# GNN stack, layers 0 and 1: two waits placed in front of GpSimd's indirect DMAs of the node stage

**Trace summary.** How to read it: one execution, slowest core, us unless ns; L and a number is a source line. 1 busy time by engine, 2 the same in 40 slices (tenths; PEclk the granted TensorE clock), 3 DMA queues, 4 the chain that set the end, 5 groups by cost and what they waited for, 6 DMA issues and landing times. The chain is left out here.

```text
span 5679.4 us, 83389 instructions
## 1 busy us (share of the span) xinstructions
PE 4772.0 (84%) x20419; PEld 2940.9 (52%) x20419; DVE 4088.3 (72%) x7765; ACT 3393.1 (60%) x8245; POOL 4169.0 (73%) x4026
## 2 busy tenths in 40 slices
PE   7999999999999989999999899999979964333332
PEld 4666666666666534444444377767656642222221
DVE  5666666666666648888888799999977756555555
ACT  5777777777777744444444377777756533333333
POOL 7777777777777667766666188888877767777777
PEclk9999999999999999999999899999966655555555
DMA  4444444444444436555555499999966643223222
GB/s 117 130 123 124 126 129 127 127 123 123 123 124 124 128 95 197 165 167 167 167 161 163 139 374 395 396 385 378 372 201 189 183 126 91 82 81 83 81 82 66
DMA packets 471013, 955.82 MB, mean 168 GB/s; under 512 B 118094, under 2 KB 187770, under 8 KB 470808
## 3 DMA queue, kind: packets, MB, share of 16 engines
q1 hardware_dynamic: 365448, 802.80, 42.5%
q0 software_dynamic: 100352, 149.23, 10.8%
q10 hardware_dynamic: 5008, 1.60, 0.1%
HBM read 571.40 MB, written 387.38 MB: 169 GB/s over the span
## 5 line engine op out<-in xcount | busy, mean ns | idle before, releaser
L146 POOL DMA_INDIRECT ring_rows<-t_rows,home_cols x784 | 783.6, 999 | 374.8 <-issue 216.1
L829 DVE TENSOR_TENSOR p_r<-p_s,p_r 128x512 f32<-128x512 f32 x588 | 403.0, 686 | 290.2 <-ACT p_s L762 270.4
L762 ACT ACTIVATE p_s<-p_ps,cols 128x512 f32<-128x512 f32 x588 | 404.2, 687 | 315.6 <-PE p_ps L704 206.2
L146 POOL DMA_INDIRECT u_rows<-t_rows,home_cols x392 | 401.2, 1024 | 143.2 <-issue 119.1
L146 POOL DMA_INDIRECT p_xs<-in_x,src_cols x392 | 410.9, 1048 | 122.0 <-issue 119.1
L639 POOL DMA_INDIRECT home<-edge_row_cols,scatter_cols x392 | 398.0, 1015 | 130.3 <-issue 119.1
L146 POOL DMA_INDIRECT p_xd<-in_x,dst_cols x392 | 403.6, 1030 | 108.7 <-issue 107.5
L153 POOL DMA_INDIRECT out<-u_res,scatter_cols x392 | 392.5, 1001 | 119.4 <-issue 116.7
L1067 POOL DMA_INDIRECT home_cols<-home,src_cols x380 | 379.4, 999 | 115.7 <-issue 115.7
L1159 ACT ACTIVATE q_s<-q_ps,cols 128x512 f32<-128x512 f32 x294 | 202.0, 687 | 385.9 <-PE q_ps L1136 352.2
L186 PE MATMUL u_ps_s<-ident,u_weighted 128*128 128x128 f32 x392 | 108.7, 433 | 360.5 <-DVE u_weighted L1927 360.3
(11 more groups left out here) (289 smaller groups left out, 14174.5 us busy)
## 6 DMA issues: line engine op xcount, KB each, us to landing
p_x<-in_x SPq DMA_DIRECT2D x98, 512.0 KB, 5.0
t_rows<-p_o SPq DMA_DIRECT2D x98, 512.0 KB, 4.2
hT<-p_r SPq DMA_DIRECT2D x98, 512.0 KB
q_hn<-hT SPq DMA_DIRECT2D x98, 512.0 KB, 4.0
r_h<-hT SPq DMA_DIRECT2D x98, 512.0 KB
r_x<-t_rows SPq DMA_DIRECT2D x98, 512.0 KB
t_rows<-r_y SPq DMA_DIRECT2D x98, 512.0 KB, 7.2
t_rows<-r_x SPq DMA_DIRECT2D x98, 512.0 KB, 6.0
```

The lines of the kernel that those rows point to most:

```text
L146: nc.gpsimd.indirect_dma_start(out=rows[:, j, :], out_offset=None, in_=table, in_offset=bass.IndirectOffsetOnAxis(ap=idx[:, j:j + 1], axis ...
L762: nc.scalar.activation(act_out[i][:, :], flat(bank_r), ACT.Silu, bias=col(LS0 + i)).then_inc(r_act[i], 1)
L829: nc.vector.tensor_tensor(hs[i + 1][:, n.of(4 if i == 2 else 2), :], act_out[i][:, :], hs[i][:, n.of(2), :], ALU.add).then_inc(r_added[i], 1)
```

**Old kernel.**

| | us |
|---|---|
| median of three runs (5676.52 to 5682.16) | 5678.45 |
| the profiled execution, its own time | 5681.17 |
| its span in the trace | 5679.4 |
| busy over the span: TensorE, VectorE, ScalarE, GpSimd | 4772.0, 4088.3, 3393.1, 4169.0 |
| 98 map scatters of four (L639), first start to last start | 30.1 to 1953.0 |
| `p_rs` (L649), first start to last start | 45.6 to 1993.8 |

**Reference program.**

```python
# layer 0
diff = x[dst] - x[src]
max_diff = segment_max(diff, dst)            # 0 where a node has no edge
x = layernorm(x + relu(concatenate([x, max_diff], 1) @ W + b))
# layer 1, the part of a node without edges
x = swish(x @ lin_W.T + lin_b)
h = concatenate([swish(lin1(root1(x))), swish(lin2(root2(x)))], 1) @ cat_W.T + cat_b + x
for i in range(3):
    h = swish(h @ lins_W[i].T + lins_b[i]) + h
```

**Patch.** The issuing of the map scatters becomes a helper, and two waits are added. The gathers of source rows of iteration e come after `active` has reached 2e-4 (the activation that ends the even step of pair e-1), and the scatters after `counted` has reached 3e-2 (the statistics of the odd node step of pair e-1). The order of GpSimd's instructions stays as it was.

```diff
+            def map_rows(e, tiles):
+                for j in tiles:
+                    k = e * G + j
+                    nc.gpsimd.indirect_dma_start(
+                        out=tab["home"], out_offset=bass.IndirectOffsetOnAxis(ap=s["scat"][:, k:k + 1], axis=0),
+                        in_=s["at"][:, k:k + 1], in_offset=None, bounds_check=NB * BLK - 1,
+                        oob_is_err=False).then_inc(mapped, DMA)
+
...
                 e = t
                 if live(e, EB):
+                    after(pool, active, 2 * e - 4)
                     after(pool, s_turned, e - 1)
                     if e >= 1:
                         gather(nc, xs[:, e % 2], a["x"], s["src"][:, e * G:(e + 1) * G], xs_in[e % 2])
-                    for j in range(G):
-                        k = e * G + j
-                        nc.gpsimd.indirect_dma_start(
-                            out=tab["home"], out_offset=bass.IndirectOffsetOnAxis(ap=s["scat"][:, k:k + 1], axis=0),
-                            in_=s["at"][:, k:k + 1], in_offset=None, bounds_check=NB * BLK - 1,
-                            oob_is_err=False).then_inc(mapped, DMA)
+                    after(pool, counted, 3 * e - 2)
+                    map_rows(e, range(G))
                 q = Turn(0, t - 1, 1 << 16)
                 if q.live(QB):
                     lo, hi = batch(q)
                     pool.wait_ge(guarded, q.b + 1)
```

**Effect.** New time over old: 1.0084, so slower.

| | before | after |
|---|---|---|
| median (range), us | 5678.91 (5676.52 to 5684.34) | 5725.53 (5720.38 to 5738.44) |
| ratio to before, 95% interval | | 1.0084 (1.0073 to 1.0095) |
| span of the profiled execution, us | 5679.4 | 5719.7 |
| last `p_rs` starts at, us | 1993.85 | 2040.06 |

What follows compares the result with a forecast made beforehand. The prediction took TensorE to bound the stage, with the steady pace kept. It summed 5678.45 us plus about 2 us, for the first pairs' guessed loss, to 5680 us, with a range of 5673 to 5696 us.

Steps and rivals of the forecast that it cites:

- TensorE bounds the stage, and a later GpSimd costs only what reaches TensorE: Stage from 1000 to 1900 us: TensorE busy 900.00 of 900 us, GpSimd 671.12, so an earlier GpSimd cannot shorten it.
- The source gathers shift by about 1.0 us and end together with the statistics: GpSimd's four source gathers: start moves from 1007.40 to 1008.44, they take 5.42 us and end near 1013.86, statistics at 1013.87.
- The pow is 0.2 to 0.5 us late: GpSimd's pow in each pair: reached near 1019.1 instead of waiting for `p_guard` until 1018.90, with VectorE late as well.
- The sum itself: GpSimd before its pow: four scatters of 5.07 us, released by statistics ending at 1013.87, bring it there near 1019.1.
- 0.69 us of slack: VectorE to TensorE: residual add ends at 1005.03, weight load starts at 1005.72; slack said to exceed the pow's delay.
- The first pairs: Thinly filled pairs at the stage's start: a guessed loss of 0 to 4 us.
- The way to a slower kernel: GpSimd's longer issues make the pow 0.85 us late, 0.16 over the slack, in 98 pairs: 16 us, 5694 us; chance 0.22.

**Why the prediction was wrong.**

The main cause of the loss is the new wait of GpSimd's four map scatters on the odd node step's statistics, since they stand ahead of the pow whose result VectorE needs. `p_guard` is ready 4.94 or 4.86 us behind those statistics, by turns. The first of the four scatters starts 0.81 us behind them and the four hold GpSimd for 5.28 or 5.54 us, so the pow of -0.5 that makes `p_rs` starts 1.15 or 1.49 us after `p_guard` (2.45 us in every eighth pair) where it had started 0.09 us after it. VectorE waits for `p_rs` in order, its residual add comes late, and TensorE waits for that: a pair of steps took 19.94 us before, and with a pow 1.49 us late it takes 0.64 us more. With this wait alone the kernel took 5730.09 us, with the other wait alone 5682.86, with the scatters moved behind the pow 5679.32, and the kernel before with its pow delayed to 1.1 to 1.5 us behind `p_guard`, by a spare pow ahead of it, took 5716.93, against 5679.20 for the kernel before.

- "TensorE bounds the stage, and a later GpSimd costs only what reaches TensorE": right. TensorE was busy for 900.00 of 900 us before and for 884.71 after, at a granted clock of 1.00 both times, and the loss of 46.6 us is the sum over the pairs of what the late pow takes beyond the slack.
- "The source gathers shift by about 1.0 us and end together with the statistics": right, by two small misses that cancel. They ended at 1014.02, the statistics at 1013.99, but the first gather started 0.26 us behind the activation and not at its end, and the four took 5.21 us and not 5.42. Left alone, this shift makes the pow 0.4 to 0.5 us late and costs nothing in the steady pairs.
- "The pow is 0.2 to 0.5 us late": this step failed. Two terms were too small. The first scatter was taken to start as the statistics end, and it starts 0.81 us later (0.80 to 0.82 in 89 of 90 pairs), whether GpSimd was already waiting or just arrived. And the four scatters were given 5.07 us, taken from one pair of before, where they took 4.9 or 5.1; after the change they take 5.28 and 5.54 us by turns, and why they are longer no run shows. So 0.81 + 5.54 - 4.86 is 1.49 us, and 0.81 + 5.28 - 4.94 is 1.15 us. The sum itself also holds a slip: 1013.87 plus 5.07 is 1018.94 and not 1019.1, so by its own terms the pow would have been later than before by 0.04 us.
- "0.69 us of slack": right in size. The pairs are of two kinds by turns, with a pow of 2.3 us and with one of 2.7 us. In the first kind the pow starts 1.06 us later than before and the pair takes 0.08 us longer, in the second 1.40 us later and 0.64 us longer, so 1.0 and 0.8 us are absorbed before TensorE feels it.
- The first pairs were guessed to lose 0 to 4 us. They lost nothing that shows: the third pow started at 81.08 us after the change and at 81.76 before.
- The way to a slower kernel was named, a pow pushed past the slack, and priced at 16 us with a pow 0.85 us late. It was given a chance of 0.22, beside a delay worked out without the time from the release to the first scatter. The mechanism was the named one, and the size of the delay decided.

The Trainium skill, in Perfetto Trace Analysis, the summary of the profiler window per engine type, says that the window of a VectorE instruction leaves out the propagation of its semaphore. The trace agrees in so far as a gap stands behind the end of the statistics. Why it is 0.81 us there and 0.26 us from the activation's end to the first gather, no run tells.

**What to carry to other kernels.**

Before a wait is put into an in-order engine, sum what stands between that wait and the next result that others need: its release to the first start, plus all the work behind it, against the time from the release to the moment at which that result could be made. Idle time ahead of such a result (1.0 and 2.1 us here) is not spare for work that is held back to the last moment. If work must be held back, put it behind the result, where the same four scatters cost nothing (5679.32 us against 5679.20).

**What the runs showed of the hardware.**

- By the profile, an indirect scatter started 0.81 us after the VectorE statistics that released it, an indirect gather 0.26 us after the ScalarE activation, and a pow 0.09 us after `p_guard`; behind another indirect DMA the gap is 0.30 us.
- The pow of 128x12 takes 2.3 us in one kind of pair and 2.7 us in the other, in the same kernel, so a pow that starts 1.49 us late ends 4.2 us behind `p_guard` and not 3.8.
- In both kernels in which the scatters stand ahead of the pow and wait for the statistics (the changed one, and the one without the wait on the activation), every eighth pair has a gap of 1.90 us between the first and the second scatter, in which GpSimd waits for nothing that the trace shows:

```profile
1035.30 1.00 POOL L630 DMA_INDIRECT home<-edge_row_cols,scatter_cols  x1 [0.79 <-DVE p_st L164]
1038.20 1.09 POOL L630 DMA_INDIRECT home<-edge_row_cols,scatter_cols  x1 [1.90 <-issue]
```

From 100 to 1950 us these are ten pairs of the changed kernel; they cost 1.39 us each and not 0.08, some 13 of the 46.6 us. In the other four kernels, over the same stretch, no such gap of an indirect DMA is longer than 0.5 us. The Trainium skill, in Runtime: NRT & Kernel Launch, Instruction fetch mechanics, says that an engine's instructions are fetched in blocks of 256, which is mostly hidden. A fetch that comes due while GpSimd has no work queued would fit a regular period of eight pairs, but no run here shows the fetch, and it stays open.
